# A decoder kernel: the first turn's row sends paced by the next attention, expert blocks woven in beside the last routing, and new instruction orders

### What does this kernel compute?

```python
x = _layernorm(x + _L0_attn_ref(x, ...), axis=-1)           # causal self attention, 16 heads, rotary
x = _layernorm(x + _L0_xattn_ref(x, ctx_1024, ...), axis=-1)  # cross attention, per-head layer norm of q, k
x = _layernorm(x + _L0_ffn_ref(x, ...), axis=-1)            # gated, operands rounded to FP4 in blocks of 16
x = _layernorm(x + _L1_attn_ref(x, ...), axis=-1)           # linear attention block with convolutions and an MLP
x = _layernorm(x + _L1_xattn_ref(ctx_1024, x, ...), axis=-1)  # causal cross attention
x = _layernorm(x + _L1_ffn_ref(x, ...), axis=-1)

def _L1_ffn_ref(residual, W_router, W_gate, b_gate, W_up, b_up, W_out, b_out):
    router_probs = softmax(einsum('bsd,de->bse', residual, W_router))      # E = 8, TOP_K = 2
    top_k_probs, top_k_idx = top_k(router_probs, TOP_K)                    # then normalised
    gate = silu(einsum('bsd,edm->ebsm', residual, W_gate) + b_gate)        # M = 256
    up = einsum('bsd,edm->ebsm', residual, W_up) + b_up
    expert_out = einsum('ebsm,emd->ebsd', gate * up, W_out) + b_out
    return einsum('bse,ebsd->bsd', expert_weights, expert_out)
```

### What was edited?

The turn-0 sends of a stream each get a wait: send number 2t + k goes out after that many transposes of the same stream's next self attention. The load of block 0 waits for the first stream's last transposed attention tile (`p_turned`) and not for its whole routing; TensorE's block 0 waits for the last shifted scores, its first output product for the first stream's last norm sum. Blocks 0 to 5 all use PSUM bank 1 for gate and up, so each waits until the one before it is consumed; from block 6 on banks 1 and 2 alternate as before. In its last turn the first stream's share product uses bank 2 in place of 3, and the transposed shares lie in `work` and not in `k4`, which the blocks' weights take. All four orders are new lists.

```diff
 BLOCKS = (2 * TOKENS + EXPERTS * (P - 1)) // P
 ROWS = (EXPERTS - 1) * TOKENS + BLOCKS * P
 DEPTH, YDEPTH, WDEPTH, BATCH = 6, 4, 3, 3
+NARROW = 6
 
 FULL = [max(0, -(-(2 * TOK * (n + 1) - EXPERTS * (P - 1)) // P)) for n in range(CHUNKS - 1)]
 PHASES = [FULL[1]] + [b - a for a, b in zip(FULL[1:], FULL[2:])] + [BLOCKS - FULL[-1]]
 ORDER = {
     "pe": (
-        0, 1, 0, 2, 1, 0, 2, 2, 0, 1, 1, 0, 1, 1, 0, 3, 3, 0, 2, 1, 0, 2, 1, 0, 2, 1, 0, 1, 1, 0, 3, 1, 0,
...
+        1, 1, 0, 1, 1, 0, 2, 1, 0, 1, 2, 0, 1, 1, 0, 2, 1, 0, 1, 2, 0, 2, 1, 0, 1, 1, 0, 3, 1, 0, 1, 1, 0, 2,
...
+        1, 0, 1, 1, 0, 1, 0, 1, 0, 1, 0, 1, 2, 0, 1, 3, 0, 3, 0, 1, 0, 1, 1, 0, 1, 2, 0, 1, 119,),
...
...
             h.slot = sb(name + "slot", [P, 2, TILES], U32)
             h.pay = placed(work, 0, TILES, ROW)
             h.acc = placed(work, TILES * ROW, TILES, P)
-            h.ewT = placed(h.k4, 3 * TOK, TOK)[0:EXPERTS, :]
+            h.ewT = placed(work, 3 * TOK, TOK)[0:EXPERTS, :]
             h.work = work
 
             h.xt_turned = Mark(sem(name + "xt_turned"), h, EACH["xt_turned"])
...
             plan[n] = fp4_gu[:, at:at + c]
             at += c
 
+        def proj_bank(b):
+
+            return 1 if b < NARROW else 1 + b % 2
+
+        def bank_free(b):
+
+            return b if b <= NARROW else b - 1
+
+        def share_bank(h):
+
+            return 2 if h is first and h.turn == PASSES - 1 else 3
+
         def col(name):
             return cols[:, COL[name]:COL[name] + 1]
 
...
                     yield
                     n = PHASE[b]
                     if b == 0:
-                        sp.wait_ge(*first.route_dve.at(0, PASSES))
+                        sp.wait_ge(*first.p_turned.at(0, PASSES))
                         sp.wait_ge(*second.sent.at(0, PASSES - 1))
                     if b == STARTS[n]:
                         sp.wait_ge(planned, PLANNED[n])
...
                 if h.turn + 1 < PASSES:
                     yield from open_queries(h, h.turn + 1)
                 yield
-                pe.wait_ge(*h.route_dve.at(ROUTE_DVE["rows"]))
-                for t in range(TILES):
-                    ins = pe.transpose(h.ps[0:EXPERTS, 3, tile(t)], h.pay[:, t, P:P + EXPERTS], ident)
+                pe.wait_ge(*h.route_dve.at(ROUTE_DVE["taken" if share_bank(h) == 2 else "rows"]))
+                for t in range(TILES):
+                    ins = pe.transpose(h.ps[0:EXPERTS, share_bank(h), tile(t)], h.pay[:, t, P:P + EXPERTS], ident)
                 ins.then_inc(h.route_pe.sem, 1)
                 yield
                 pe.wait_ge(*h.route_act.at(ROUTE_ACT["shares_here"]))
                 for t in range(TILES):
-                    ins = pe.matmul(h.ps[:, 3, tile(t)], h.ewT[:, tile(t)], bout[:, :], start=True, stop=True)
+                    ins = pe.matmul(h.ps[:, share_bank(h), tile(t)], h.ewT[:, tile(t)], bout[:, :], start=True, stop=True)
                 ins.then_inc(h.route_pe.sem, 1)
 
             def blocks_of_experts():
...
                 def gate_up(b):
                     pe.wait_ge(xbT_here, b + 1)
                     pe.wait_ge(b_weights, b + 1)
-                    if b >= 2:
-                        pe.wait_ge(b_hid, b - 1)
+                    if b == 0:
+                        pe.wait_ge(*first.shifted.at(0, PASSES))
+                    if b == NARROW:
+                        pe.wait_ge(*first.route_dve.at(0, PASSES))
+                    if bank_free(b):
+                        pe.wait_ge(b_hid, bank_free(b))
                     for m in range(2 * EM // P):
-                        ins = pe.matmul(ps[:, 1 + b % 2, tile(m)], wb[:, b % WDEPTH, tile(m)], xbT[:, b % 2, :], start=True, stop=True)
+                        ins = pe.matmul(ps[:, proj_bank(b), tile(m)], wb[:, b % WDEPTH, tile(m)], xbT[:, b % 2, :], start=True, stop=True)
                     ins.then_inc(b_proj, 1)
 
                 def expert(b):
...
                 def out_part(b):
                     e = expert(b)
                     pe.wait_ge(b_hid, b + 1)
-                    if b >= 1:
+                    if b == 0:
+                        pe.wait_ge(*first.summed.at(0, PASSES))
+                    else:
                         pe.wait_ge(yb_here, b)
                     for m in range(2):
                         ins = pe.matmul(ps[:, 3, 0:P], bhid[:, b % 2, tile(m)],
 ORDER = {
     "pe": (
-        0, 1, 0, 2, 1, 0, 2, 2, 0, 1, 1, 0, 1, 1, 0, 3, 3, 0, 2, 1, 0, 2, 1, 0, 2, 1, 0, 1, 1, 0, 3, 1, 0,
...
+        1, 1, 0, 1, 1, 0, 2, 1, 0, 1, 2, 0, 1, 1, 0, 2, 1, 0, 1, 2, 0, 2, 1, 0, 1, 1, 0, 3, 1, 0, 1, 1, 0, 2,
...
+        1, 0, 1, 1, 0, 1, 0, 1, 0, 1, 0, 1, 2, 0, 1, 3, 0, 3, 0, 1, 0, 1, 1, 0, 1, 2, 0, 1, 119,),
...
...
                     if b >= 2:
                         act.wait_ge(b_hid, b - 1)
                     for m in range(EM // P):
-                        ins = act.activation(bsg[:, b % 2, tile(m)], ps[:, 1 + b % 2, tile(m)], ACT.Silu,
+                        ins = act.activation(bsg[:, b % 2, tile(m)], ps[:, proj_bank(b), tile(m)], ACT.Silu,
                                              bias=wb[:, b % WDEPTH, 2 * EM + m:2 * EM + m + 1])
                     ins.then_inc(b_silu, 1)
 
...
                     act.activation(yb[:, b % YDEPTH, :], ps[:, 3, 0:P], ACT.Identity, scale=pair[:, g % 3, k, 0:1]).then_inc(yb_here, 1)
 
                 yield
+                act.wait_ge(*first.mixed.at(0, PASSES))
                 take(0)
                 for b in range(BLOCKS + 2):
                     if b < BLOCKS:
...
                 dve.tensor_copy(h.slot[:, :, :], h.topf[:, :, :]).then_inc(h.route_dve.sem, 1)
                 yield
                 dve.wait_ge(*h.route_pe.at(ROUTE_PE["bias_mix"]))
-                dve.tensor_tensor(h.acc[:, :, :], h.ps[:, 3, :].rearrange("p (t d) -> p t d", d=P), h.pay[:, :, 0:P],
+                dve.tensor_tensor(h.acc[:, :, :], h.ps[:, share_bank(h), :].rearrange("p (t d) -> p t d", d=P), h.pay[:, :, 0:P],
                                   ALU.add).then_inc(h.route_dve.sem, 1)
                 if n:
                     yield from plan_blocks(n - 1)
...
                     if b >= 2:
                         dve.wait_ge(b_out, b - 1)
                     for m in range(EM // P):
-                        ins = dve.scalar_tensor_tensor(bhid[:, b % 2, tile(m)], ps[:, 1 + b % 2, EM + P * m:EM + P * m + P],
+                        ins = dve.scalar_tensor_tensor(bhid[:, b % 2, tile(m)], ps[:, proj_bank(b), EM + P * m:EM + P * m + P],
                                                        wb[:, b % WDEPTH, 2 * EM + 2 + m:2 * EM + 3 + m], bsg[:, b % 2, tile(m)], ALU.add, ALU.mult)
                     ins.then_inc(b_hid, 1)
 
                 yield
-                dve.wait_ge(*first.route_dve.at(0, PASSES))
-                dve.wait_ge(*first.route_pe.at(0, PASSES))
-                dve.wait_ge(*first.route_act.at(0, PASSES))
+                dve.wait_ge(*first.mixed.at(0, PASSES))
                 weigh(0)
                 for b in range(BLOCKS):
                     if BATCH_OF[b][1] == 0:
...
                     for k in range(2):
                         if t or k:
                             yield
+                            if h.turn + 1 < PASSES:
+                                pool.wait_ge(*h.p_turned.at(2 * t + k, h.turn + 1))
                         pool.indirect_dma_start(rows_io, bass.IndirectOffsetOnAxis(ap=h.slot[:, k, t:t + 1], axis=0),
                                                 h.pay[:, t, :], None).then_inc(h.sent.sem, 16)
 
```

More of the change, by code:

```diff
@@ L1269, in routing @@
                 act.wait_ge(*h.route_pe.at(ROUTE_PE["shares_turned"]))
-                act.activation(h.ewT[:, :], h.ps[0:EXPERTS, 3, 0:TOK], ACT.Copy).then_inc(h.route_act.sem, 1)
+                act.activation(h.ewT[:, :], h.ps[0:EXPERTS, share_bank(h), 0:TOK], ACT.Copy).then_inc(h.route_act.sem, 1)
             def blocks_of_experts():
```

### What does the profiler show before the change?

The page is one execution under the profiler, slowest core; times in us unless marked ns, Lnnn a source line. Parts: engine busy times, 40 slices in busy tenths (PEclk is TensorE's granted clock), DMA queues, the critical chain, the costliest instruction groups (busy, mean ns, idle before and its releaser), DMA issues.

```text
span 768.7 us, 14044 instructions
## 1 busy us (share of the span) xinstructions
PE 577.5 (75%) x4938; PEld 395.6 (51%) x4938; DVE 531.2 (69%) x1520; ACT 327.5 (43%) x642; POOL 199.6 (26%) x312
## 2 busy tenths in 40 slices
PE   5788668766688789777875685676886987679884
PEld 2466536444355347543564463453542675567861
DVE  8757677888767667682686778996756767455633
ACT  2643345312375455242544451115744642345532
POOL 2303301201203501137043011112025033454543
PEclk9997669887799979587898797879997885699998
DMA  8993000000000000011000000000000001132225
GB/s 262 325 298 106 28 1 2 1 0 0 2 1 1 0 1 3 0 29 55 6 6 0 1 3 0 1 1 1 0 1 1 2 2 38 58 97 65 74 76 136
DMA packets 45557, 32.35 MB, mean 42 GB/s; under 512 B 4281, under 2 KB 43457, under 8 KB 45361
## 3 DMA queue, kind: packets, MB, share of 16 engines
q1 hardware_dynamic: 41104, 25.49, 12.0%
q0 software_dynamic: 2272, 4.92, 1.9%
q10 hardware_dynamic: 2112, 1.05, 0.5%
HBM read 13.83 MB, written 17.62 MB: 41 GB/s over the span
## 4 chain that ended last, share of the span: by engine, by line
PE 44%; DVE 29%; ACT 11%; issue 7%; POOL 4%; another core or an unknown queue 2%; DMA 2%; SPq 0%; DVEq 0%; ACTq 0%; POOLq 0%
PE ps L994 6%; PE ps L650 5%; PE ps L631 5%; PE ps L694 5%; DVE s_row_max L1418 3%; PE ps L1008 2%; DVE s_probs L1423 2%; ACT s_probs L1145 2%; DVE s_r L1387 1%; PE ps L916 1%; PE ps L921 1%; PE ps L662 1%; PE ps L643 1%; DVE s_x L1399 1%
## 5 line engine op out<-in xcount | busy, mean ns | idle before, releaser
L1964 POOL TENSOR_TENSOR s_rs<-s_mv,eps 128x1 f32<-128x1 f32 x80 | 17.1, 215 | 355.1 <-DVE s_mv L1393 354.9
L1418 DVE TENSOR_REDUCE s_row_max<-ps 128x16 f32<-128x1024 f32 x48 | 58.6, 1221 | 62.8 <-PE ps L650 47.5
L1125 ACT ACTIVATE s_pT<-ps 128x512 f32<-128x512 f32 x96 | 55.7, 594 | 59.0 <-PE ps L631 46.5
L631 PE MATMUL ps<-tabs,s_probs 128*128 128x128 f32 x384 | 64.4, 301 | 21.2 <-ACT s_probs L1145 13.4
L650 PE MATMUL ps<-s_k,s_q 64*64 64x256 f32 x768 | 66.7, 457 | 12.5 <-ACT s_q L1095 9.9
L631 PEld LDWEIGHTS ps<-tabs,s_probs 128*128 128x128 f32 x384 | 45.3, 151 | 43.0 <-ACT s_probs L1145 22.1
L1145 ACT ACTIVATE s_probs<-s_probs 128x1024 f32<-128x1024 f32 x48 | 50.7, 1055 | 23.7 <-DVE s_probs L1423 23.3
L1423 DVE TENSOR_TENSOR s_probs<-ps,s_row_max 128x1024 f32<-128x1024 f32 x48 | 58.6, 1222 | 1.3
L694 PE MATMUL ps<-s_v,s_pT 128*64 128x18 f32 x1536 | 55.9, 217 | 3.5 <-issue 1.4
L694 PEld LDWEIGHTS ps<-s_v,s_pT 128*64 128x64 f32 x1536 | 52.0, 145 | 11.7 <-issue 10.7
L994 PE MATMUL ps<-s_pT,s_k 128*128 128x128 f32 x312 | 47.8, 301 | 4.1 <-issue 2.2
(11 more groups left out here) (290 smaller groups left out, 1268.0 us busy)
## 6 DMA issues: line engine op xcount, KB each, us to landing
rows_io<-zero_rows SPq DMA_DIRECT2D x9, 1152.0 KB, 11.9
s_probs<-rows_io SPq DMA_DIRECT2D x39, 72.0 KB
s_xin<-in_x SPq DMA_DIRECT2D x4, 256.0 KB, 4.8
s_cin<-in_ctx SPq DMA_DIRECT2D x4, 256.0 KB, 4.7
wgu<-in_wg SPq DMA_DIRECT2D x1, 1024.0 KB
wgu<-in_wu SPq DMA_DIRECT2D x1, 1024.0 KB
wo<-in_wo SPq DMA_DIRECT2D x1, 1024.0 KB
out_x<-s_work SPq DMA_DIRECT2D x4, 256.0 KB, 2.3
```

Source lines behind the costliest of these rows:

```text
L631: ins = pe.transpose(h.ps[:, 2, tile(j)], h.probs[:, t % 2, 8 * part + 2 * j:8 * part + 2 * j + 2, :] .rearrange("p h k -> p (h k)"), ident)
L1125: act.activation(h.pT[:, t % 2, 4 * part:4 * part + 4, :].rearrange("p j q -> p (j q)"), h.ps[:, 2, :], ACT.Copy).then_inc(h.pT_here.sem, 1)
L1418: dve.tensor_reduce(h.row_max[:, t % 2, :], s3, AX, ALU.max).then_inc(h.max_here.sem, 1)
```

### How long did it take before?

| | before |
|---|---|
| median of 3 runs | 770.38 us (760.72 to 771.47) |
| profiled execution | 770.75 us, span 768.7 us |
| mean granted TensorE clock | 0.851 of full speed |
| PE / DVE busy | 577.5 us (75%) / 531.2 us (69%) |
| ACT / POOL busy | 327.5 us (43%) / 199.6 us (26%) |
| chain that ended last | PE 44%, DVE 29%, ACT 11%, issue 7%, POOL 4% |
| L2008, the sends | 32, 31.2 us busy on POOL |
| L2017, the blocks' result writes | 39, 38.1 us busy on POOL |
| L1284, a block's activation | 78, 367 ns each |
| L1889, a block's product | 78, 344 ns each |

### Did it help?

New time over old: 1.0127, so slower.

| | before | changed |
|---|---|---|
| median of 10 runs each | 769.45 us (760.72 to 777.72) | 778.02 us (773.27 to 781.62) |
| ratio to before | | 1.0127, 95% interval 1.0078 to 1.0177 |
| profiled span | 768.7 us | 775.2 us |
| PE / DVE busy | 577.5 / 531.2 us | 574.1 / 526.4 us |
| mean granted TensorE clock | 0.851 | 0.863 |

The account below looks back on a forecast made before the run. Where the change acts, no engine was taken to be full: work stands still while GpSimd issues indirect sends. The sum was 770.4 - 8 (paced sends) - 4 (earlier blocks) - 1 (new orders) = 757 us, range 743 to 768.

Parts of the forecast that it names:

- the paced sends: Middle of the run: tying each first-turn send to a transposed half tile returns 8 us of VectorE's 11.7 us idle time.
- the earlier expert blocks: Tail: starting some 10 us early, losing 1.4 us on six blocks sharing one bank, leaves 2 to 5 us; 4 taken.
- the new orders: All engines: reordered lists carry no instruction less; given 1 us gained and much of the range.
- The reading of the hole: Middle, from 346.28 to past 364.21: GpSimd's back-to-back indirect sends hold up the other engines; VectorE idles 11.69 us.
- The way to the other side: Early blocks take VectorE and TensorE from attentions, paced sends delay GpSimd: 15 us lost against 8 won, 777 us.

### Why was the prediction wrong?

The forecast was 757 us for a kernel that took 769.45 us, made up of 8 us from the paced sends, 4 us from the earlier expert blocks and 1 us from the new orders. The changed kernel took 778.02 us, outside the range of 743 to 768. The main cause is the third term, which had the wrong sign and a tenth of the size: with nothing changed but the order in which each engine takes the two streams' steps, the kernel took 780.45 us against 768.25 us beside it, a ratio of 1.0144 (1.0092 to 1.0196). The changed kernel with the old four order lists put back took 765.61 us, 0.9953 (0.9919 to 0.9986) of the kernel before, and the two ratios multiplied, 1.0096, lie inside the interval of the change as a whole (1.0078 to 1.0177).

**The paced sends, forecast 8 us: right.** Pacing alone, in the kernel before, took 761.54 against 768.25 us, a ratio of 0.9887 (0.9824 to 0.9950), or 6.7 us by the medians. In the traces the self attention of turn 1 went from 90.7 to 83.0 us, and VectorE's idle time of 11.69 us became 2.62 us. The reading of the hole, that GpSimd's run of sends held up the other engines, is borne out: only waits ahead of the sends were added. (The run was read as about 16 sends in 20 us; it is 15 in 18.9 us, and the sixteenth goes out at 391.33.) In the changed kernel the traces have the gain too: without the pacing its self attention takes 95.8 us and with it 87.4, of which the next stage gives back 4.0. By the times, 1.0206 of the kernel before without the pacing and 1.0127 with it, the gain is likely there but not resolved, since the intervals overlap.

**The earlier expert blocks, forecast 4 us: no gain.** The 4 us were made up of a start some 10 us early and a loss of 1.4 us on each of six blocks that share a PSUM bank. These two give 10 - 8.4 = 1.6 us and not the 2 to 5 that were written. Both sizes were about right: block 0's first activation came 9.8 us sooner after the second stream's last layer norm (10.2 against 20.0 us), and six blocks on, 3.1 us of that lead were left. The step that failed is that a lead at the first blocks reaches the end. At block 9 it was 0.4 us, at block 17 the changed kernel was 1.7 us behind (65.4 against 63.7 us), and the end came at 132.5 us against 131.1. From block 17 on the blocks need the rows of all tokens, and block 17's first activation follows the last send by 13.5 to 13.7 us in seven of the eight traces (15.5 in the other). That send came no sooner: 51.8 us after that norm, against 50.2 before. By this reading the send has to move before the end can, and the sum had no term for it; no run moved it alone. The sends of the last turn also hold the early blocks up, as it was said they might: while GpSimd issued seven indirect DMAs in a row, ScalarE left block 5's finished product lying for 3.1 us. That this is the same effect as in the middle of the run is read from the trace and not tried. What the one bank costs the whole kernel isn't resolved: 0.9953 with the bank, the early load and the pacing but the old orders, and 0.9887 with the pacing alone, in intervals that overlap. Nor is the effect of the early blocks: 1.0206 with them and 1.0144 without, in two kernels with the new stream order and no pacing.

**The new orders, forecast 1 us gained: some 11 us lost.** They hold no instruction more or less, and this was taken to mean that they could be left to the range. But in the traces each engine takes its list in turn, so an order decides what stands behind each wait. Two places can be seen. In turn 0's linear block VectorE has the first stream's product, which needs an exponential behind a table load of ScalarE, ahead of the second stream's normalisation. Here are VectorE, and ScalarE's table load, in the timeline of the changed kernel:

```profile
207.37 1.02 POOL L1997 TENSOR_TENSOR s_nrs<-s_nrs,minus_half 128x4 f32<-128x4 f32 x1
...
208.10 1.28 ACT L1245 ACT_TABLE_LOAD   x1
...
210.12 0.69 DVE L1647 SCALAR_TENSOR_TENSOR s_kT<-s_k,s_kT 128x512 f32<-128x512 f32 x1 [3.11 <-ACT s_k L1245]
...
210.73 1.36 DVE L1634 TENSOR_SCALAR s_k<-ps,s_nmv,s_nrs 128x128 f32<-128x128 f32 x4
```

The normalisation (L1634) had its last input from GpSimd at 207.37 + 1.02 = 208.39 us and ran at 210.73, 2.3 us later, behind the product and its 3.11 us of idling. In the kernel before the same two stand the other way round (lines 1612 and 1625 there):

```profile
209.99 1.36 DVE L1612 TENSOR_SCALAR s_k<-ps,s_nmv,s_nrs 128x128 f32<-128x128 f32 x4 [1.49 <-POOL s_nrs L1977]
...
212.75 0.69 DVE L1625 SCALAR_TENSOR_TENSOR s_kT<-s_k,s_kT 128x512 f32<-128x512 f32 x1 [1.40 <-ACT s_k L1224]
```

There the normalisation runs as soon as its input is there (1.49 us of idling) and the product too (1.40 us). VectorE idles about as long in both, 2.89 and 3.11 us; what the new order adds is that the second stream's ready work starts 2.3 us late. With the order alone changed, the same product, ahead of the same normalisation, has the same 3.11 us of idling before it. This stage took 72.0 to 72.1 us in the four traces with the new order there, the changed kernel's among them, and 69.3 to 69.5 us in the four with the old one. The second place is the end of turn 1's cross attention. With the new order in turn 1's two attentions alone, steps of the first stream that lead into its FFN stand there behind two reciprocals of the second stream that wait 2.02 and 1.52 us for TensorE. They run 2.29 and 2.27 us after what they read is there; the second half of the quantising starts 6.3 us later than with all orders old, VectorE works 19.77 us of 30 and not 26.18, and the granted clock is 0.54 and 0.67 in two windows of 15 us where it was 0.72 and 0.82. That kernel took 775.43 us (1.0029 of the kernel before), and the changed kernel with the old order in these two stages alone 777.59 us (1.0068): set against 0.9953 with all orders old and 1.0127 with all new, this stretch holds 4.5 to 6 us. The rest is spread over the other stages. One of them, turn 0's causal cross attention, took 50.6 us in two traces with the new order there and 56.1 us in two others, against 48.3 to 49.8 with the old one, and why it varies is open. That these particular places cost what the stages show was read from the traces and not tried by moving them alone.

Two sentences of the Trainium skill bear on this. The Trainium skill's "PSUM — Partial Sum Buffer", in the section "Engine vs sequencer instructions", says that the queues of ScalarE, VectorE and GpSimdE are strict FIFO. The trace agrees: VectorE stood idle from 208.39 to 210.12 us with the normalisation ready and did not take it ahead of the product. The Trainium skill's "ScalarE: Activation LUTs", in "What ACT_TABLE_LOAD costs", gives about 1283 ns for the load itself; the trace's table load takes 1.28 us.

**The way to the other side** was put at 777 us, close to what came, but for another reason. It was said that early blocks would take the engines from the attentions and that late sends would hold GpSimd; pacing alone was faster, and the loss is there without pacing and without early blocks. That the time would stay within 2% of the kernel before was given 0.58, and it did, but on the slow side. The range, to 768 us, had no room for the 1.3% that came: a term with no instruction to its name was given 1 us, while it touched the order on all four engines of a kernel in which VectorE is busy 69% of the span and stands idle in the rest.

### What carries over to other kernels?

When an engine's instructions are reordered, cost the order itself: look in the trace for each wait of the fullest engine, and ask whose work, already ready, now stands behind it. A reordering that comes bundled with a real gain should be timed alone; here the gain (0.9887) and the loss (1.0144) hid each other. Before work is moved to an earlier place, look for what the work behind it waits for: here the last 22 blocks wait for the last send, and an early start of the first ones was used up by then. A wait put in front of work in a queue can make the kernel faster, as here where it broke up a run of indirect sends beside which the other engines stood still.

### What was not expected of the hardware?

A run of indirect sends from GpSimd, one each 1.26 us, seems harmless at first, and then TensorE slows to a trickle. In the kernel before the sends start at 346.28; VectorE's hole begins at 354.5, and TensorE then does this (timeline of TensorE, kernel before):

```profile
357.28 1.55 PE L650 MATMUL ps<-s_k,s_q 64*64 64x256 f32 x7
359.12 0.43 PE L650 MATMUL ps<-s_k,s_q 64*64 64x256 f32 x2 [0.29 <-issue]
359.80 0.37 PE L650 MATMUL ps<-s_k,s_q 64*64 64x256 f32 x1 [0.26 <-issue]
361.20 1.31 PE L650 MATMUL ps<-s_k,s_q 64*64 64x256 f32 x4 [1.02 <-issue]
363.33 1.01 PE L650 MATMUL ps<-s_k,s_q 64*64 64x256 f32 x2 [0.82 <-issue]
```

Sixteen of these matmuls are given 0.86 to 1.03 us in most places of the traces, and 1.95 us at 346.74 in this one, where the granted clock is 0.50. Here they take some 7 us, at a granted clock of 1.00 from 355 to 360 and 0.67 from 360 to 365, while the DMA engines are 17% busy. The holes seen are 11.7 us with 15 sends in a row, 7.5 us with 12, 4.15 us with five sends near each other after nine spread ones, and 2.62 us, with five in a row, in the kernel paced and otherwise as before. What in the chip holds TensorE back is open: the profile says "issue" or "remote", and none of the runs tells one cause from another.
